# Gated linear attention on one core: pc copy behind the second q unit, products ahead of the column load, wide state update, new opening order

**Profiler page.** The page is one execution under the profiler, slowest core; times in us unless marked ns, Lnnn a source line. Parts: engine busy times, 40 slices in busy tenths (PEclk is TensorE's granted clock), DMA queues, the critical chain, the costliest instruction groups (busy, mean ns, idle before and its releaser), DMA issues. The chain is left out here.

```text
span 2185.2 us, 71079 instructions
## 1 busy us (share of the span) xinstructions
PE 2043.6 (94%) x28424; PEld 1762.4 (81%) x28424; DVE 1481.9 (68%) x3308; ACT 667.8 (31%) x1288; POOL 358.0 (16%) x367
## 2 busy tenths in 40 slices
PE   5899999999999899999989999999799999999998
PEld 4788888888888788888878888888678888888887
DVE  6667776777777677777777777777655555555554
ACT  4333333333333333333333333333311111111111
POOL 1211111122111113211112321111000000000000
PEclk9999999999999999999999999999999999999999
DMA  6233333333323333332433333334333333333332
GB/s 194 80 84 83 87 88 106 95 101 99 85 85 103 90 100 101 94 87 83 109 86 106 104 83 87 91 103 116 108 109 113 108 110 115 115 115 115 114 111 77
DMA packets 204592, 220.81 MB, mean 101 GB/s; under 512 B 31360, under 2 KB 146560, under 8 KB 204544
## 3 DMA queue, kind: packets, MB, share of 16 engines
q1 hardware_dynamic: 204544, 220.13, 34.4%
HBM read 168.59 MB, written 51.44 MB: 101 GB/s over the span
## 5 line engine op out<-in xcount | busy, mean ns | idle before, releaser
L1204 PE MATMUL G<-w_hi,xT_hi 128*128 128x512 f32 x1024 | 409.3, 400 | 6.9 <-DVE xT_lo L835 4.4
L1204 PE MATMUL G<-w_lo,xT_hi 128*128 128x512 f32 x1024 | 401.6, 392 | 0.0
L1204 PE MATMUL G<-w_hi,xT_lo 128*128 128x512 f32 x1024 | 400.2, 391 | 0.0
L1204 PE MATMUL G<-xT_hi,w_hi 128*128 128x256 f32 x1024 | 289.6, 283 | 1.2 <-DVE w_lo L842 1.2
L1204 PE MATMUL G<-xT_lo,w_hi 128*128 128x256 f32 x1024 | 289.8, 283 | 0.0
L1204 PE MATMUL G<-xT_hi,w_lo 128*128 128x256 f32 x1024 | 289.8, 283 | 0.0
L697 ACT ACTIVATE relu_t<-G 128x512 f32<-128x512 f32 x256 | 152.8, 597 | 406.5 <-PE G L1204 406.5
L1204 PEld LDWEIGHTS G<-w_hi,xT_hi 128*128 128x128 f32 x1024 | 193.7, 189 | 49.1 <-DVE xT_lo L835 4.8
L1204 PEld LDWEIGHTS G<-w_hi,xT_lo 128*128 128x128 f32 x1024 | 193.4, 189 | 41.9
L1204 PEld LDWEIGHTS G<-w_lo,xT_hi 128*128 128x128 f32 x1024 | 193.8, 189 | 35.8
L925 DVE SCALAR_TENSOR_TENSOR qT<-exp_t,relu_t 128x512 f32<-128x512 f32 x128 | 96.3, 753 | 176.6 <-issue 94.8
(11 more groups left out here) (131 smaller groups left out, 3678.9 us busy)
## 6 DMA issues: line engine op xcount, KB each, us to landing
abc<-decay_rows SPq DMA_DIRECT2D x256, 128.0 KB, 3.5
pbc<-product_rows SPq DMA_DIRECT2D x256, 128.0 KB, 3.5
attn_rows<-attn SPq DMA_DIRECT2D x512, 64.0 KB, 2.0
at_rows<-attn_rows SPq DMA_DIRECT2D x64, 512.0 KB, 3.4
xt<-in_x SPq DMA_DIRECT2D x64, 256.0 KB, 3.0
x_in<-in_x SPq DMA_DIRECT2D x64, 256.0 KB, 3.5
out_rows<-xt SPq DMA_DIRECT2D x64, 256.0 KB, 2.0
xT_in<-in_xT SPq DMA_DIRECT2D x31, 512.0 KB, 4.6
```

Source lines behind the costliest of these rows:

```text
L1204: made = nc.tensor.matmul(to, lhs, rhs, start=(n == 0), stop=(n == len(passes) - 1))
```

**Timings so far.**

- median of 3: 2180.26 us (2179.45 to 2181.51)
- profiled execution: 2187.04 us, its span 2185.2 us
- PE busy: 2043.6 us (94%)
- DVE busy: 1481.9 us (68%)
- ACT busy: 667.8 us (31%)
- POOL busy: 358.0 us (16%)
- granted TensorE clock, mean: 0.989

**Reference program.**

```python
def _layernorm(x, axis=-1, eps=1e-05):
    m = jnp.mean(x, axis=axis, keepdims=True)
    v = jnp.var(x, axis=axis, keepdims=True)
    return (x - m) / jnp.sqrt(v + eps)

# B, N, D = 4, 2048, 512;  H, Dh = 16, 64;  all float32
q, k, v = (x @ Wq), (x @ Wk), (x @ Wv)        # as (B, H, N, Dh)
q, k = elu(q) + 1, elu(k) + 1
a = sigmoid(x @ Wa + ba + 2.0)                # one decay per head and token
# scan over the tokens, per batch and head, S (Dh x Dh) and z (Dh) from zero:
    S = at[..., None, None] * S + kt[..., :, None] * vt[..., None, :]
    z = at[..., None] * z + kt
    num = jnp.einsum('bhk,bhkv->bhv', qt, S)
    den = jnp.einsum('bhk,bhk->bh', qt, z) + eps
    out = num / den[..., None]
x = x + (out as (B, N, H*Dh)) @ Wo            # scan applied to _layernorm(x)
x = x + (einsum('bsk,nk->bsn', _layernorm(x), CB) * (SCB / 127) + bias)
```

**Modification.** ScalarE copies pc behind the second q unit of a pair instead of ahead of it, and the first pc copy is in step 0. SyncE asks for the products of half 1 ahead of storing the decays, and for those of half 0 ahead of the column load, and waits for less in between. The state update of one half, eight operations of 65 columns that multiply and add, becomes three of 260 columns (add, multiply, add); a fourth, carried_on, multiplies the carried state by the next step's decay at the end of the step. VectorE's order changes: decays right behind the state of half 0, x_lo(0) between the masks, D of half 0 behind the q units. In the opening the weight slabs are split at other places and TensorE makes the second k and v units of step 0 before delta(0).

```diff
--- before.py
+++ after.py
@@ -167,6 +167,7 @@
         M = sb("M", [128, 2, HH, L])
         S = [sb(f"S{b}", [128, PT, E]) for b in range(2)]
         S_mid = sb("S_mid", [128, PT, E])
+        S_part = sb("S_part", [128, PT, E])
         qs = sb("qs", [128, PT, C])
         num_sb = [sb(f"num_sb{r}", [128, 2, GH, E]) for r in range(2)]
         den = sb("den", [128, H])
@@ -292,6 +293,8 @@
         num_copied = [sem(f"num_copied{r}") for r in range(2)]
         delta_ready = [sem(f"delta_ready{r}") for r in range(2)]
         mid_ready = [sem(f"mid_ready{r}") for r in range(2)]
+        carry_ready = [sem(f"carry_ready{r}") for r in range(2)]
+        mid_scaled = [sem(f"mid_scaled{r}") for r in range(2)]
         state_ready = [sem(f"state_ready{r}") for r in range(2)]
         den_ready = [sem(f"den_ready{r}") for r in range(2)]
         rden_ready = [sem(f"rden_ready{r}") for r in range(2)]
@@ -370,6 +373,12 @@
             for n, u in enumerate(order):
                 for kt in range(KT):
                     sp.dma_start(raw[KT * n + kt], slab(u)[:, kt, :]).then_inc(raw_loaded[n], 16)
+                if n == 2:
+                    sp.wait_ge(stats_ready, 1)
+                    for s in range(2):
+                        sp.wait_ge(xnT_ready[s], 1)
+                        sp.dma_start(xt[s][:, :], x_rows[C * (2 + s):C * (2 + s) + C, :]).then_inc(x_loaded[s], 16)
+
             def output_weights():
 
                 sp.wait_ge(w_lo_ready, NU * KT)
@@ -437,8 +446,10 @@
                                      decay_rows[bass.ds(n, 1), at:at + HH * L].broadcast_to([64, HH * L]))\
                             .then_inc(abc_loaded[r], 16)
 
-                def spread_products(r, n):
-
+                def products(r, n):
+
+                    wait(sp, qs_ready[r], one[0 - r])
+                    wait(sp, pc_ready, one[0])
                     for e in range(2):
                         sp.dma_start(pbc[64 * e:64 * e + 64, twos(r), :],
                                      product_rows[bass.ds(n, 1), HH * C * r:HH * C * (r + 1)]
@@ -461,8 +472,6 @@
                     for s in range(2):
                         later = row(sp, i + 3 + s)
                         sp.wait_ge(stats_ready, pairs[1])
-                        if not exists(i):
-                            sp.wait_ge(xnT_ready[s], 1)
                         sp.dma_start(xt[s][:, :], x_rows[bass.ds(later, C), :]).then_inc(x_loaded[s], 16)
 
                 def load_columns():
@@ -489,38 +498,34 @@
                         .then_inc(norm_loaded, 16)
 
                 gates = b == 1 and exists(i + 1)
-                second = isinstance(i, int) and i == 0
                 if isinstance(i, int) and i == NC - 3:
                     output_weights()
-                if b == 0 and exists(i + 2) and not second:
+                if b == 0 and exists(i + 2):
                     store_norm()
                 if exists(i):
                     spread_decays(1, this)
                 if b == 0 and exists(i + 1):
                     spread_decays(0, coming)
-                if b == 1 and exists(i + 3):
+                if b == 1 and exists(i + 3) and exists(i):
                     load_rows()
                 if exists(i - 2):
                     store_rows(1, i - 2, one[-2])
+                if b == 1 and exists(i):
+                    products(1, this)
                 if gates:
                     store_decays()
                     if not exists(i):
                         sp.wait_ge(w_lo_ready, KT)
                     spread_decays(0, coming)
+                    products(0, coming)
                     if exists(i + 3):
                         load_columns()
                 if b == 0 and exists(i + 2):
-                    if second:
-                        store_norm()
                     spread_norm()
-                if exists(i - 1):
-                    sp.wait_ge(qs_ready[1], one[-1])
-                if exists(i):
-                    sp.wait_ge(qs_ready[0], one[0])
-                    sp.wait_ge(pc_ready, one[0])
-                    spread_products(1, this)
-                if exists(i + 1):
-                    spread_products(0, coming)
+                if b == 0 and exists(i):
+                    products(1, this)
+                if b == 0 and exists(i + 1):
+                    products(0, coming)
                 if exists(i - 1):
                     store_rows(0, i - 1, one[-1])
                 if isinstance(i, int) and i == NC - 2:
@@ -576,6 +581,7 @@
             pool.memset(wa[:, :, H:L], 0.0)
             for b in range(2):
                 pool.memset(S[b][:, :, :], 0.0)
+            pool.memset(S_part[:, :, :], 0.0)
             for b in range(2):
                 pool.memset(v1[b][:, :, DH:E], 1.0)
             pool.wait_ge(blank, 3)
@@ -730,14 +736,16 @@
                     act.activation(v1[1 - b][:, hs(r), 0:DH], G1[:, :].rearrange("p (h d) -> p h d", h=HU), ACT.Copy)\
                         .then_inc(v_ready[r], 1)
 
-                def chunk_decay():
-                    held = slice(0 if exists(i + 1) else GH, PT if exists(i) else GH)
-                    if exists(i + 1):
-                        act.wait_ge(pbc_loaded[0], c32[1])
-                        wait(act, state_ready[0], one[0])
-                    if exists(i):
-                        act.wait_ge(pbc_loaded[1], c32[0])
-                        wait(act, state_ready[1], one[-1])
+                def chunk_decay(n, counted, products0, products1):
+
+                    held = slice(0 if exists(n + 1) else GH, PT if exists(n) else GH)
+                    if exists(n + 1):
+                        act.wait_ge(pbc_loaded[0], products0)
+                        if exists(n):
+                            act.wait_ge(state_ready[0], counted[0])
+                    if exists(n):
+                        act.wait_ge(pbc_loaded[1], products1)
+                        wait(act, state_ready[1], counted[-1])
                     act.activation(pc[:, held, :], pbc[:, held, L - 1:C:L], ACT.Copy).then_inc(pc_ready, 1)
 
                 if exists(i) or exists(i - 1):
@@ -752,15 +760,15 @@
                     x_hi(0)
                 if exists(i - 1):
                     copy_num(0)
-                if second:
-                    split_hi(4)
                 if gates and not first:
                     exp_logits()
+                if second:
+                    split_hi(5)
                 if exists(i):
                     k1_parts()
-                    if second:
-                        split_hi(5)
                     copy_v(1)
+                if second:
+                    chunk_decay(-1, None, 32, None)
                 if gates:
                     if not first:
                         x_hi(1)
@@ -769,19 +777,19 @@
                         split_hi(2)
                         exp_logits()
                     q_parts(0)
-                    if not first:
-                        chunk_decay()
                     q_parts(1)
                     if first:
                         split_hi(3)
-                        chunk_decay()
+                        split_hi(4)
+                    else:
+                        chunk_decay(i, one, c32[1], c32[0])
                     copy_v(0)
                 elif b == 1 and exists(i):
-                    chunk_decay()
+                    chunk_decay(i, one, None, c32[0])
                     rows_hi(1, 0)
                 elif exists(i):
                     q_parts(2)
-                    chunk_decay()
+                    chunk_decay(i, one, c32[1], c32[0])
                     q_parts(3)
                     if exists(i + 1):
                         k0_parts()
@@ -935,6 +943,14 @@
                                             D[:, hs(r), L - 1:L].broadcast_to([128, HH, E]),
                                             ALU.mult).then_inc(vw_ready[r], 1)
 
+                def delta_of(a):
+
+                    return DS[:, U * a:U * a + W].rearrange("p (j d) -> p j d", d=E)
+
+                def spread_over(t, r, a):
+
+                    return t[:, twos(r), a:a + 1].broadcast_to([128, GH, E])
+
                 def state(r):
 
                     dve.wait_ge(delta_ready[r], one[0 - r])
@@ -942,17 +958,22 @@
                     wait(dve, inter_ready[r], one[-1 - r])
                     if r == 0 and b == 1 and exists(i + 1):
                         dve.wait_ge(z_ready, pairs[1])
-                    for j in range(GH):
-                        two = GH * r + j
-                        made = nc.vector.scalar_tensor_tensor(S_mid[:, two, :], S[b][:, two, :], pc[:, two, 0:1],
-                                                              DS[:, E * j:E * j + E], ALU.mult, ALU.add)
-                    made.then_inc(mid_ready[r], 1)
+                    wait(dve, carry_ready[r], one[-1 - r])
+                    nc.vector.tensor_tensor(S_mid[:, twos(r), :], S_part[:, twos(r), :], delta_of(0),
```

(64 more changed lines are left out.)

**Forecast.** TensorE was taken as the limit over the first two thirds of the span. Its two waits, 66.8 us, plus about 16 outside, less 5, gave 78; with 5 for the opening, 2180 - 83 = 2097 us, range 2083 to 2128.

**After the run.** Change in run time: -4.3%.

The changed kernel took 2087.96 us (2085.34 to 2088.68, 4 runs) against 2180.89 us before on the same chip: ratio 0.957, 95% interval 0.9553 to 0.9586, that is 92.9 us less. The profiled execution has a span of 2086.9 us instead of 2185.2; the mean granted clock is 0.993 (0.989 before). The profiled execution of the kernel before took 2187.04 us, 6 us more than the median of its timed ones, and that of the changed kernel 2088.68 us, 0.7 us more, so the two spans differ by 98.3 us where the medians differ by 92.9.

The account below looks back on a forecast made before the run.

Parts of the forecast that it names:

- Both waits vanish in the loop: TensorE's waits for kT (38.3 us) and the state (28.5 us) between 300 and 1400 us both end; 78 us with pairs outside.
- pc would be copied near 709 us: ScalarE in the traced pair: products of half 0 land near 709 instead of about 712.0 us; pc then costs 0.23 us.
- the decays leave about 1 us earlier: Decays in the traced pair: leaving about 1 us earlier was one reason for products landing near 709 us.
- The state's chain starts about 2.5 us sooner: Chain vw and state update before the deltas, which waited 1.28 us: starts about 2.5 us sooner, with v.
- Three wide operations in 1.2 us instead of 1.7: State update on VectorE: three wide operations take about 1.2 us where eight narrow ones took 1.7 us.
- The multiply ahead falls into idle time: VectorE: about 0.8 us for both halves fits in its idle time, 2.79 us before a q unit.
- Opening, 5 us credited: Start of the kernel: the 8.2 us wait for kT hangs on the same pc copy; 5 us credited, weight slabs still to come.
- The feared queue order: DMA queue: products(1) ahead of storing decays might push the chain back 3 us, giving 2210 us; chance of slower overall 0.04.

**Why the prediction was right.**

The main cause: in the kernel before, ScalarE stood 5.2 us in every pair of steps (77.7 us in 15 cases from 600 to 1280 us) in front of a 0.23 us copy, pc, that waited for products of decays on their way through DRAM. A q unit, v and kT (the turned k) stood behind it in its queue. TensorE paid twice a pair: 1.68 us of waiting for kT before the scores, and 1.28 us before the deltas for the state S, whose chain begins with that q unit. With pc copied behind the q unit and the products asked for sooner, and nothing else changed, the kernel took 2100.7 us against 2187.6 us on the same chip (ratio 0.961), and both waits were gone but for two cases; the whole change has a ratio of 0.957 (2087.96 us). How much of that is the place of pc and how much the order of the queue wasn't tried.

Point by point, where the loop is the stretch of 30 pairs of steps between the gate logits of step 1 and the last ones:

- Both waits vanish in the loop: right. TensorE's idle time there fell from 92.9 to 15.7 us, 77.2 us less, where I had counted 78 us. The 30 pairs gave 84.3 us (47.8 to 45.0 us a pair), since matmuls that no wait parts also overlap more; that term was missing.
- pc would be copied near 709 us in the pair of the trace: nearly right. It was copied at 709.26 us in a pair that runs 0.62 us ahead of that one, so 0.9 us later than forecast and 2.1 us sooner than before. One reason given for it was wrong. I had the decays leave about 1 us earlier. VectorE did finish them sooner, 3.9 us after it read the logits instead of 6.1, but the queue first waits for the scaled q and then issues the products of half 1, which takes 1.54 us; the storing began 6.4 us after the logits, against 6.2 us before. What brought the products forward is that only two issues, and no column load, stand between the decays' spread and the landing: the last product is asked for 5.8 us after storing begins instead of 7.9 us. They also landed faster, after 3.0 us in the median instead of 4.2 us.
- The state's chain starts about 2.5 us sooner: it started 3.2 us sooner, 17.9 us after the logits instead of 21.1 us. Three wide operations in 1.2 us instead of 1.7: they took 1.36 us from start to end, against 1.75 us. They weren't needed to end the wait: with the eight narrow operations put back into the changed kernel it took 2096.4 us (ratio 0.959, interval 0.9563 to 0.9611), and no wait for the state came back. The earlier start was enough. The medians of the three wide operations are 424 to 429 ns. The Trainium skill, in "VectorE: DVE Perf Modes", section "The TRN2 errata", gives (N+151)/0.96 ns for a float32 tensor_tensor add, from which I estimate 428 ns for N = 260; the trace agrees.
- The multiply ahead falls into idle time: right in the main, but in another place than the one named. It ran behind D and ahead of vw, 0.74 us for both halves, where VectorE waited 0.43 us for v in the run with the old state update put back; vw began 16.9 us after the logits with it and 16.8 us without it. The idle time that the prediction named, before the second q unit, fell from 2.79 to 1.22 us because that unit came sooner.
- Opening, 5 us credited: 8.2 us measured (67.9 to 59.7 us at the end of step 1's logits). ScalarE had stood 6.76 us before the first pc copy, and the scores' wait for kT fell from 8.21 to 3.31 us. The new opening makes the gain, not the parts of the loop: in the four traces with it, step 1's logits end at 58.5 to 59.7 us, in the four with the old one at 66.7 to 67.9 us, wherever pc, the queue's order, the decays and the state update stand. The runs don't divide it among the first pc copy moved to step 0, the moved weight slabs and the new order of the units.
- The rest of the span gave 5.8 us that weren't forecast. The 280 us in the middle of the projections took the same time (280.0 and 279.6 us); 3.1 us lie in the handover between the scan and the projections, where the granted clock was 0.91 before and 0.93 after, and 2.3 us in the last 285 us, at 0.99 and 1.00. That the change caused them isn't shown: the traced execution of the kernel before was 6 us above the median of its timed ones.
- The feared queue order, products of half 1 ahead of storing the decays, did delay the storing: with the old order it began 4.0 us after the logits instead of 6.4 us. But D never waited for its decays between 600 and 1280 us (before: 9.1 us in 15 cases), and no wait of TensorE came of it.

What the prediction didn't see is that the parts do the same work. Alone, each against the kernel before, they gave 81.7 us (pc and queue), 57.5 us (VectorE's early decays) and 26.4 us (wide update) of the 30 pairs: 165.6 us in sum, of which 84.3 us can be had together. The queue shows the overlap. The last product is asked for 14.1 us after the logits in the kernel before, 11.9 us with pc and the queue changed, 12.3 us with early decays alone and 12.2 us with everything: either part brings it about 2 us forward, and both together no more. So the two parts that I took for the cause, put back alone in the changed kernel, lost only 16.2 us there (2103.9 us in all, ratio 0.962): the earlier decays with the shorter state had the last product asked for after 12.0 us, 2.1 us sooner than before, which is more than the 1.68 us that kT was late. The two parts are sufficient for nearly all of the loop's gain, but most of it can be had without them. The wait for kT ended almost fully with either of pc and queue or early decays. The wait for the state ended only where the second q unit no longer stood behind pc: it was 33.3 us in 29 cases with early decays alone, 14.7 us in 23 cases with pc and the queue put back, where the wide update and the moved D are in as well, and 11.1 us in 20 cases with pc alone put back.

**What to carry to other kernels.**

A short operation that waits for a round trip through DRAM should stand in its engine's queue behind all work that is ready, since what waits behind it is charged to engines that never touch it: look for an engine that has idle time (ScalarE was 31% busy here) and yet releases the bottleneck late. The Trainium skill states in "Perfetto Trace Analysis", section "Tensor Engine Instruction", that the queues of VectorE, ScalarE and GpSimd are strict FIFO. The trace agrees: ScalarE stood 5.53 us before pc, and the q unit that became ready meanwhile was emptied only behind it. Where several parts of a change shorten one late chain, test each alone and each left out: the first tells what suffices, the second what is needed, and only both show that their gains don't add.

**What the runs showed of the hardware.**

- Issues in the DMA queue cost the queue itself: two issues of the spread products took 1.54 us, and the decays, ready at 742.12 us behind them, were issued at 744.64 us; of these 2.5 us the queue waited 0.8 us for the scaled q and spent the rest on the two issues.
- The same four issues of the spread products landed later right behind the 512 KB column load. From 600 to 1280 us of the kernel before, 15 groups of four behind it landed after 3.9 to 4.6 us (medians of a group) and 14 groups of four in the other steps after 3.0 to 3.4 us. In the changed kernel the groups of two ahead of the column load landed after 2.9 to 3.3 us and the groups of four after 3.0 to 3.4 us, so the number of issues isn't what makes the difference.
- Four operations of 128x65 with a scalar took 0.85 us together and one of 128x260 0.43 us, yet the state's chain shrank only from 1.75 to 1.36 us, since fused multiply-adds became separate operations, each waiting for the one before.
